# A fused two-layer conditioned transformer: attention masks moved from TensorE products to VectorE adds, and up chunks over four PSUM banks

**Trace summary.** How to read it: one execution, slowest core, us unless ns; L and a number is a source line. 1 busy time by engine, 2 the same in 40 slices (tenths; PEclk the granted TensorE clock), 3 DMA queues, 4 the chain that set the end, 5 groups by cost and what they waited for, 6 DMA issues and landing times.

```text
span 885.4 us, 19791 instructions
## 1 busy us (share of the span) xinstructions
PE 846.5 (96%) x7500; PEld 731.6 (83%) x7500; DVE 615.5 (70%) x1606; ACT 552.0 (62%) x1025; POOL 373.3 (42%) x404
## 2 busy tenths in 40 slices
PE   5979999999999999999999999999999999999978
PEld 4867988879798887978878788897988879798867
DVE  6777786868778687776858658577675857767440
ACT  3548477493856749376592865848476584847723
POOL 4515436182452717348083361614235061433424
PEclk9999999999999999999999999999999999999989
DMA  9310040300303020031200301010010101000000
GB/s 318 99 27 23 1 133 1 97 1 2 96 1 97 1 66 32 1 96 46 79 1 2 99 2 51 2 49 4 1 51 2 52 1 29 24 1 25 1 25 24
DMA packets 32975, 36.87 MB, mean 42 GB/s; under 512 B 2224, under 2 KB 30640, under 8 KB 32880
## 3 DMA queue, kind: packets, MB, share of 16 engines
q1 hardware_dynamic: 32880, 35.60, 13.7%
HBM read 27.08 MB, written 8.52 MB: 40 GB/s over the span
## 4 chain that ended last, share of the span: by engine, by line
PE 79%; ACT 12%; issue 5%; DVE 3%; DMA 1%; POOLq 0%; POOL 0%; SPq 0%; DVEq 0%; ACTq 0%
PE bank_l L483 20%; PE bank_l L351 11%; PE bank_t L351 8%; PE bank_o L448 6%; PE bank_o L437 6%; PE bank_s L351 5%; PE bank_t L421 4%; ACT probs L917 4%; ACT hid_full L938 4%; PE bank_l L465 4%; PE bank_s L408 3%; PE bank_o L351 3%; ACT L938 2%; PE bank_o L442 2%; PE bank_l L337 2%
## 5 line engine op out<-in xcount | busy, mean ns | idle before, releaser
L1101 POOL TENSOR_TENSOR hid_lo<-hid_full,hid_hi 128x512 fp32r<-128x512 f32 x128 | 162.9, 1301 | 56.5 <-ACT hid_hi L950 56.0
L483 PE MATMUL bank_l<-w_hi,hid_hi 128*128 128x256 f32 x480 | 147.1, 306 | 0.0
L483 PE MATMUL bank_l<-w_hi,hid_lo 128*128 128x256 f32 x480 | 134.5, 280 | 0.0
L483 PE MATMUL bank_l<-w_lo,hid_hi 128*128 128x256 f32 x480 | 134.3, 280 | 0.0
L713 DVE TENSOR_REDUCE row_max<-bank_s 128x8 f32<-128x512 f32 x128 | 87.8, 686 | 52.7 <-PE bank_s L408 52.3
L922 ACT ACTIVATE probsT<-bank_t 128x512 f32<-128x512 f32 x128 | 69.2, 592 | 66.9 <-PE bank_t L421 66.9
L1064 POOL TENSOR_TENSOR rstd_m<-ve_m,half_neg 128x3 f32<-128x3 f32 (+1 forms) x32 | 23.2, 726 | 185.7 <-DVE ve_m L616 185.7
L483 PEld LDWEIGHTS bank_l<-w_hi,hid_hi 128*128 128x128 f32 x480 | 91.4, 190 | 3.1
L351 PE MATMUL bank_l<-xm_hi,w_hi 128*128 128x512 f32 x192 | 83.1, 433 | 9.1 <-ACT hid_full L938 9.1
L716 DVE TENSOR_TENSOR probs<-bank_s,row_max 128x512 f32<-128x512 f32 x128 | 88.6, 692 | 4.4
L938 ACT ACTIVATE hid_full<-bank_l,cols 128x512 f32<-128x512 f32 x128 | 84.9, 687 | 9.9 <-PE bank_l L470 3.3
(11 more groups left out here) (142 smaller groups left out, 2013.4 us busy)
## 6 DMA issues: line engine op xcount, KB each, us to landing
x_in<-in_x SPq DMA_DIRECT2D x8, 512.0 KB, 6.5
gate_a<-gate_table SPq DMA_DIRECT2D x16, 256.0 KB, 4.0
gate_m<-gate_table SPq DMA_DIRECT2D x16, 256.0 KB, 5.1
between_layers<-x_attn SPq DMA_DIRECT2D x8, 512.0 KB, 5.8
x_in<-between_layers SPq DMA_DIRECT2D x8, 512.0 KB, 5.2
out<-x_attn SPq DMA_DIRECT2D x7, 512.0 KB, 3.2
stage<-in_w SPq DMA_DIRECT2D x2, 1024.0 KB, 9.8
early<-in_wada SPq DMA_DIRECT2D x1, 1024.0 KB, 7.7
```

The costliest lines, as they stand in the source:

```text
L483: mm = pe.matmul(bank[:, 0:D], hid[x][:, c, t * P:(t + 1) * P], w2[w][:, c, :], start=(c == x == w == 0), stop=(c == MC - 1 and x == 1))
L1101: pool.tensor_tensor(hid[1][:, c, :], hid_full[:, c % 4, :], hid[0][:, c, :].bitcast(F32), ALU.subtract).then_inc(hid_lo_done, 1)
```

**Starting point.**

| | before |
|---|---|
| time, median of 3 runs | 888.12 us (887.76 to 891.25) |
| the profiled execution: its own time | 887.21 us |
| its span in the trace | 885.4 us |
| TensorE (PE) busy | 846.5 us, 96% |
| VectorE (DVE) busy | 615.5 us, 70% |
| ScalarE (ACT) busy | 552.0 us, 62% |
| GpSimd (POOL) busy | 373.3 us, 42% |
| granted TensorE clock, mean | 0.994 |
| share of TensorE in the chain that ended last | 79% |
| share of ScalarE in it | 12% |
| share of VectorE in it | 3% |

**Computes.**

```python
# layer 0
scores = jnp.where(causal, q @ k.T * scale, -jnp.inf)
x = x + gt_a * (softmax(scores) @ v @ Wproj + bproj)
x = x + gt_m * (gelu(modulated(layernorm(x)) @ W1 + b1) @ W2 + b2)
# layer 1: the same without the gates
scores = jnp.where(key_padding_mask, -jnp.inf, q @ k.T / sqrt(HD))
```

**Patch.**

- The products that put the mask into bank_s ahead of the scores are gone, and so is their identity (both_halves). Score products no longer accumulate.
- shift has three operations in place of two: VectorE adds the mask to the scores while it copies them from PSUM into probs, and takes maximum and difference there. A bank_s is free after the add (masked) and not after the difference (shifted).
- Up chunks 2 and 3 go to bank_o[0] and bank_o[1], the others stay in bank_l.
- ScalarE takes the exponentials of the first pair ahead of all gelus, and those of the second behind all eight; before, gelus 0 to 3 stood in front of the first and 4 to 7 behind the second. The load of gelu's table ahead of its first use is gone in steps with attention.
- TensorE has another order of MLP pieces between the attention pieces.
- VectorE normalises all four tiles of the next batch ahead of add_projection, and GpSimd has another order.

```diff
+        def up_bank(c):
+            return bank_o[c - 2] if c in (2, 3) else bank_l[c % 2]
...
-                        wait(pe, shifted, BS * after_step + 7 + k)
+                        wait(pe, masked, BS * after_step + 7 + k)
...
-                    if l == 1:
-                        wait(pe, pad_ready, b + 1)
-                    else:
-                        first_use(const_loaded, 32)
                 else:
-                    wait(pe, shifted, BS * n + 2 * g)
-                for u in range(2):
-                    r = slice(u * S, (u + 1) * S)
-                    if l == 0:
-                        dst, mask = bank_s[u][:, :].rearrange("p (x k) -> p x k", k=S), causal[r, :].unsqueeze(1).to_broadcast([S, H // 2, S])
-                    else:
-                        dst = bank_s[u][:, :].rearrange("p (s x k) -> p s x k", s=2, k=S)
-                        mask = pad_bf[r, g * P:(g + 1) * P].rearrange("p (s k) -> p s k", s=2).unsqueeze(2).to_broadcast([S, 2, H // 4, S])
-                    pe.matmul(dst, both_halves[r, :], mask, start=True, stop=False)
+                    wait(pe, masked, BS * n + 2 * g)
                 for s in (2 * g, 2 * g + 1):
                     for j in range(KT):
                         for u in range(2):
                             r, at, last = slice(u * S, (u + 1) * S), (s % 2 * KT + j) * P, s % 2 == 1 and j == KT - 1
                             mm = pe.matmul(bank_s[u][:, at:at + P].rearrange("p (e k) -> p e k", e=2), qsel[r, j, s, :, :].rearrange("p a q -> p (a q)"),
-                                           kpar[r, j, :, s * S:(s + 1) * S], start=False, stop=last)
+                                           kpar[r, j, :, s * S:(s + 1) * S], start=True, stop=True)
...
+                if s < 2 and n > 0:
+                    wait(pe, gelu_done, MC * (n - 1) + 3 + s)
...
             def up(m, l, c):
-                wait(pe, gelu_done, MC * m + c - 1)
-                split_products(bank_l[c % 2][:, :], lambda k, w, x: w1[w][:, k, c * P:(c + 1) * P], lambda k, w, x: xm[x][:, k, :]).then_inc(up_done, 1)
+                if c == 2:
+                    wait(pe, *proj_read(m, NT))
+                elif c == 3 and m < 2 * NB - 1:
+                    wait(pe, v_act, 8 * (m + 1) + 4)
+                    wait(pe, v_dve, 8 * (m + 1) + 4)
+                elif c == 3:
+                    wait(pe, attnT_ready, BS * (m + 1))
+                else:
+                    wait(pe, gelu_done, MC * m + {4: 1, 5: 2, 6: 5, 7: 6}[c])
+                split_products(up_bank(c)[:, :], lambda k, w, x: w1[w][:, k, c * P:(c + 1) * P], lambda k, w, x: xm[x][:, k, :]).then_inc(up_done, 1)
...
+                elif first == 0 and not alone:
+                    wait(pe, gelu_done, MC * m + 7 + t)
...
-                for g in range(1, BS // 2):
-                    if g == 1:
-                        scores(n, l, b, 1)
-                        if st.mlp:
-                            up(m, lm, 4)
-                    for s in (2 * g - 2, 2 * g - 1):
-                        probs_transposes(n, s)
-                    if st.mlp and g == 1:
-                        up(m, lm, 5)
-                    elif st.mlp:
-                        down(m, lm, 0 if g == 2 else 2, 0, MC if g == 2 else 4)
-                    for s in (2 * g - 2, 2 * g - 1):
-                        pv(n, s)
-                    if g < 3:
-                        scores(n, l, b, g + 1)
-                    if st.mlp and g == 1:
-                        up(m, lm, 6)
-                    elif st.mlp and g == 2:
-                        down(m, lm, 1, 0, 4)
-                    elif st.mlp:
-                        down(m, lm, 2, 4, 6)
-                    for s in (2 * g - 2, 2 * g - 1):
-                        attn_transpose(n, s)
-                    if st.mlp and g == 1:
-                        up(m, lm, 7)
-                    elif st.mlp and g == 2:
-                        down(m, lm, 1, 4, MC)
-                    elif st.mlp:
-                        down(m, lm, 2, 6, MC)
-                    project(n, l, g - 1)
+                scores(n, l, b, 1)
+                def both(what, g):
+                    for s in (2 * g, 2 * g + 1):
+                        what(n, s)
+                both(probs_transposes, 0)
+                if st.mlp:
+                    up(m, lm, 4)
+                    up(m, lm, 5)
+                both(pv, 0)
+                scores(n, l, b, 2)
+                both(attn_transpose, 0)
+                if st.mlp:
+                    up(m, lm, 6)
+                    up(m, lm, 7)
+                project(n, l, 0)
+                if st.mlp:
+                    down(m, lm, 0)
+                both(probs_transposes, 1)
+                if st.mlp:
+                    down(m, lm, 1, 0, 4)
+                both(pv, 1)
+                scores(n, l, b, 3)
+                both(attn_transpose, 1)
+                if st.mlp:
+                    down(m, lm, 1, 4, MC)
+                project(n, l, 1)
+                both(probs_transposes, 2)
+                if st.mlp:
+                    down(m, lm, 2, 0, 4)
+                both(pv, 2)
+                if st.mlp:
+                    down(m, lm, 2, 4, 6)
+                both(attn_transpose, 2)
+                if st.mlp:
+                    down(m, lm, 2, 6, MC)
+                project(n, l, 2)
...
-            def shift(n, x):
-                at, src = (y.rearrange("p (g k) -> p g k", k=S) for y in (probs[:, x % 4, :], bank_s[x % 2][:, :]))
+            def shift(n, l, b, x):
+                at = probs[:, x % 4, :].rearrange("p (g k) -> p g k", k=S)
+                if l == 0:
+                    mask = causal[:, :].unsqueeze(1).to_broadcast([P, H // 2, S])
+                    to, src = (y.rearrange("p (x k) -> p x k", k=S) for y in (probs[:, x % 4, :], bank_s[x % 2][:, :]))
+                else:
+                    mask = pad_bf[:, x // 2 * P:(x // 2 + 1) * P].rearrange("p (s k) -> p s k", s=2).unsqueeze(2).to_broadcast([P, 2, H // 4, S])
+                    to, src = (y.rearrange("p (s x k) -> p s x k", s=2, k=S) for y in (probs[:, x % 4, :], bank_s[x % 2][:, :]))
+                if l == 1 and x == 0:
+                    wait(dve, pad_ready, b + 1)
                 wait(dve, scores_done, BS * n + x + 1)
-                dve.tensor_reduce(row_max[:, x % 2, :], src, AX.X, ALU.max).then_inc(max_done, 1)
+                wait(dve, probsT_done, BS * n + x - 3)
+                dve.tensor_tensor(to, src, mask, ALU.add).then_inc(masked, 1)
+                wait(dve, masked, BS * n + x + 1)
+                dve.tensor_reduce(row_max[:, x % 2, :], at, AX.X, ALU.max).then_inc(max_done, 1)
                 wait(dve, max_done, BS * n + x + 1)
-                wait(dve, probsT_done, BS * n + x - 3)
-                dve.tensor_tensor(at, src, row_max[:, x % 2, :].unsqueeze(2).to_broadcast([P, H // 2, S]), ALU.subtract).then_inc(shifted, 1)
...
                     if g == 3 and st.nxt and n > 0:
-                        normalise_a(n + 1, m if st.mlp else -1, (0,))
+                        normalise_a(n + 1, m if st.mlp else -1)
...
-                    if g == 3 and st.nxt and n > 0:
-                        normalise_a(n + 1, m if st.mlp else -1, (1,))
...
-                if st.mlp:
-                    load_gelu()
-                    gelu(m, lm, 0)
-                    gelu(m, lm, 1)
-                    hidden_hi(m, 0)
-                    hidden_hi(m, 1)
-                    gelu(m, lm, 2)
-                    hidden_hi(m, 2)
-                    gelu(m, lm, 3)
                 if n == 0:
                     weights_hi(stage_w1[0], w1, w1_loaded[0], w1_hi[0])
                 exps(n, 0)
                 exps(n, 1)
                 if n == 0:
                     w2_rounded(0)
-                if st.mlp:
-                    hidden_hi(m, 3)
-                if n == NB - 1:
-                    act.wait_ge(v_done, NT * NB)
-                    weights_hi(stage_wqkv[1], wqkv, wqkv_loaded[1], wqkv_hi[1])
                 if n == NB + 1:
                     act.wait_ge(down_done, NT * NB)
                     w2_rounded(1)
-                for g in range(1, BS // 2):
+                if st.mlp:
+                    gelu(m, lm, 0)
+                    gelu(m, lm, 1)
+                    hidden_hi(m, 0)
+                    hidden_hi(m, 1)
+                    gelu(m, lm, 2)
+                read_probsT(n, 0)
+                read_probsT(n, 1)
+                if st.mlp:
+                    gelu(m, lm, 3)
+                    for c in (4, 5):
+                        hidden_hi(m, c - 2)
+                        gelu(m, lm, c)
+                    hidden_hi(m, 4)
+                else:
+                    exps(n, 2)
+                    exps(n, 3)
+                read_attnT(n, 0)
+                read_attnT(n, 1)
+                if st.mlp:
+                    hidden_hi(m, 5)
+                    for c in (6, 7):
```

(67 more changed lines are left out.)

**Estimate beforehand.** The prediction took TensorE, busy for 96% of the span, to bound the kernel: 888 - 20.5 for the mask products + 9 for waits on VectorE = 877 us, with a range of 862 to 892 us.

**Effect.** New time over old: 1.067, so slower.

The changed kernel takes 948.55 us (median; 946.88 to 950.50), the kernel before in the same comparison 888.42 us. The ratio is 1.067, with a 95% interval of 1.065 to 1.069: 60 us slower, where 11 us faster was forecast.

A forecast was written before the change was run, and what follows sets the result against it.

The forecast's parts named there:

- 9 us for VectorE's added work: Layer 0, third pair's division: TensorE expected to wait about 1.1 us in each of 8 steps, 9 us.
- the mask products count nearly in full, 20.5 us: TensorE's chain: a mask pair takes 0.32 us; four pairs in each of 16 steps, 20.5 us, leave TensorE.
- An add out of PSUM takes about 0.65 us, maximum and difference from SBUF stay near what they were: VectorE's shift: 128 adds of 128x512 at about 0.65 us; difference stays near 692 ns, maximum near 686.
- TensorE waits 1.1 us in each step of layer 0: At the third pair's division VectorE has 1.04 us idle against 1.3 us added; 8 waits, next to nothing in layer 1.
- On ScalarE and the banks gain and loss cancel: Fewer table switches and four banks gain; eight gelus before the second pair's exponentials and closer down of tile 0 lose.
- The strongest way to a slower time: VectorE, at about 80% busy, becomes the pace in both layers; 30 of 83 us come through, giving 897 us.
- its 83 us: VectorE's added work in all: 128 adds, about 0.65 us each, 1.3 us a pair, mostly into idle time.

**Why the prediction was wrong.**

The main cause of the 60 us is VectorE's new work: a third operation for each half of a pair of sequences, and a difference that now reads both of its operands from SBUF, where it meets GpSimd. The new order and the banks do not cost it by themselves. With the masks moved and order and banks left as they were the kernel took 949.4 us; with order and banks changed and the masks left on TensorE it took 888.0 us, against 889.0 before. The forecast put 9 us for VectorE's added work; it measured 66 us in the old order (883.8 us without any masks, 949.4 with the masks on VectorE). Point by point:

- **TensorE bounds the kernel, so the mask products count nearly in full, 20.5 us.** The bound was read rightly, the price was not. With the mask products left out and nothing added the kernel took 883.8 us, so they were worth 5.2 us (3 to 6 by the interval). The chain gave them 0.32 us a pair, but that time was shared with what the score products need anyway: these took 0.89 us behind a mask pair and 1.09 to 1.14 us without one, so a pair saves about 0.1 us. A row's share of the chain is not what the kernel gains without it.
- **An add out of PSUM takes about 0.65 us, maximum and difference from SBUF stay near what they were.** Near for the add (685 ns) and for the maximum (686 ns both times). It failed for the difference, 909 ns instead of 692 (1118 in the old order), and this is the step that cost most. With both operands in SBUF it takes 0.69 us while GpSimd rests and mostly 1.4 to 1.8 us where GpSimd is already subtracting low parts, and GpSimd's operation grows too, from 1301 to 1386 ns. With the same three operations out of PSUM, in the old order, difference and GpSimd were back at 691 and 1299 ns and the kernel took 909.6 us instead of 949.4. The Trainium skill, "SBUF — State Buffer", section "Who interferes with whom", states that a VectorE instruction with two SBUF inputs contends with a GpSimd instruction that reads SBUF. The same page's section "Summary: rules for kernel authors" states that the second to start is blocked until the first is done. The traces agree in kind and nearly in size: where a subtraction of 1.40 us had begun on GpSimd 0.02 us earlier, the difference took 1.81 us, where a full block would make it 1.38 + 0.69 = 2.07. One that began 0.43 us ahead of GpSimd took 0.69 us, and a maximum or an add from PSUM beside GpSimd kept 0.69 us.
- The sign of it was in the trace of before. Adding two 128x256 operands in SBUF took 582 ns on average, adding with one of them in PSUM 425, and one such addition took 1.18 us at 300.48, while GpSimd subtracted from 297.61 to 302.82. The groups of before, then its timeline:

```profile
L739 DVE TENSOR_TENSOR x_attn<-gated_a,x_in 128x256 f32<-128x256 f32 x32 | 18.6, 582 | 1.1
...
L739 DVE TENSOR_TENSOR x_attn<-bank_o,x_in 128x256 f32<-128x256 f32 x32 | 13.6, 425 | 22.9 <-PE bank_o L448 22.7
...
300.48 1.18 DVE L739 TENSOR_TENSOR x_attn<-gated_a,x_in 128x256 f32<-128x256 f32 x1
...
297.61 5.21 POOL L1101 TENSOR_TENSOR hid_lo<-hid_full,hid_hi 128x512 fp32r<-128x512 f32 x4
```

- **TensorE waits 1.1 us in each step of layer 0, 9 us in all, and next to nothing in layer 1, since VectorE is idle for the rest.** VectorE did come late where this was expected: in layer 0 it reached the third pair's division 7.4 us after the scores, with no wait left. But TensorE met the delay earlier, at down of tile 2, whose bank VectorE reads behind two shifts: 1.1 us in each of 15 steps of both layers, 16.8 us in all. So the size came out for layer 0, at another place, and layer 1 was missed. Left out was the head of a step, where VectorE starts the first shift late, straight behind other work, and has no slack. Steps grew from 52.4 to about 56 us in layer 0 and from 52.0 to 55.2 in layer 1. The first step, which has no MLP to fill in, grew from 42.8 to 51.9 us; there TensorE was busy for 6.35 us of ten instead of 8.65, and in the next ten the granted clock was 0.50 (1.2 GHz) instead of 1.00.
- **On ScalarE and the banks gain and loss cancel.** Right where VectorE has its old work: 888.0 us against 889.0. With the longer shifts the order hurts as well: TensorE waited 22.0 us for gelus that stand behind the first exponentials. Putting four gelus in front again gave back 14.5 us of the 60, but then GpSimd ran beside the first shifts and the difference took 1088 ns.
- **The strongest way to a slower time: VectorE becomes the pace, 30 of its 83 us come through, 897 us.** The right direction with the wrong size. VectorE's work grew by 110 us, though it was busy for only 77% of the span: what came through did so at the head of a step and at single waits. The kernel with the masks alone lies 949.4 - 883.8 = 66 us above the one without any masks.

The sum in measured terms, in the old order: 889.0 for the kernel before, 5.2 less without the mask products, 26 more for the third operation with its operands in PSUM (883.8 to 909.6), 40 more for having them in SBUF beside GpSimd (909.6 to 949.4). The 26 us hold a bank that comes free later, for which TensorE waited 14.0 us. In the new order the kernel with the operands in PSUM lies 42 us above the one with the masks on TensorE, and having them in SBUF adds 18.5. How these divide is less sure, since the run in PSUM waits 22.6 us for banks.

Part of this reached the time through TensorE's clock. In the old order with the masks in SBUF, TensorE waited up to 3.6 us for gelus that stand behind late exponentials, and in layer 1 the granted clock fell to 0.50 behind such a wait of 3.40 us; the mean was 0.962 against 0.981 with the operands in PSUM. Steps 11 to 15, in layer 1, took 57.3 to 58.0 us against 53.0. Steps 2 to 6, in layer 0, took 53.6 against 53.4 although the difference was slow there as well (982 ns); the waits for a gelu were at most 1.7 us long there. From the busy time of the same 7,372 products an estimate is that up to 18 of the 40 us are the lower clock (863.2 us against 844.9), and in the new order up to 10.5 of the 18.5 (858.9 against 848.4). What the clock costs by itself was not measured.

**What to carry to other kernels.**

Before work is moved between engines, price the removal by what stands behind it: a small product ahead of others may only fill time that they need to get started, here 5 us of an apparent 20. On the receiving side, look at where each operand lies and what GpSimd does meanwhile: an elementwise operation of two SBUF operands on VectorE beside one on GpSimd cost 40 us here in the old order and 18.5 us in the new, compared with the same operation reading its large operand from PSUM. And measure slack at the point of a step where the receiving engine is late, not by its idle time over the span: 270 us of idle VectorE time did not take 110 us of added work, while in most of layer 0 a slower difference added only 0.2 us to a step.

**What was not expected of the hardware.**

- VectorE's difference of two SBUF operands, 128x512: 0.69 us alone, up to 1.83 us beside GpSimd's subtraction of low parts, mean 1118 ns with the masks alone; GpSimd's 1301 ns went to 1430 ns in that run. Beside larger weight subtractions of GpSimd (128x1024, two in 5.11 us) one took 2.78 us.
- VectorE's in-place add of a mask in PSUM took 694 ns, the add from PSUM to SBUF 685 ns, the maximum 686 to 692 ns from PSUM and 686 ns from SBUF: for these shapes the place hardly matters while GpSimd is not in the way.
- Sixteen score products (64x128) took 0.89 us behind a mask pair and 1.09 to 1.14 us without it.
